# Two layers of a MetaFormer on one core: 48 tiles of the mixing normalised by GpSimd beside the experts, loads moved to the sync engine's queue, means summed in column strips

### Which function is being tuned?

```python
# layer 0: row attention with a pair bias, then graph routing and 4 experts (hidden 256)
# layer 1, mixing:
xm = mean(x, axis=2)                       # x is layer-normed per token first; (F, D)
q, k = (xm @ Wqk + bqk), split, scaled
w = softmax(einsum('bfhd,bghd->bhfg', q, k))      # 64 x 64 frames, 4 heads
v = x @ Wv + bv
out = einsum('bhfg,bgthd->bfthd', w, v) @ Wproj + bproj
# layer 1, experts: 8 experts (hidden 128), top 2, added to the tokens
```

### What does the change do?

- **Experts.** GpSimd gets new work after its four powers: for tiles 0 to 15, 16 to 31 and 32 to 47, once VectorE has taken their statistics, it computes mean and inverse deviation (nine chained operations on 128 x 16, the last a power) and normalises the 16 tiles from `X` into `TT`. SP stores each batch to `normed_rows` at groups 11, 13 and 15 of its own loop.
- **`mix_weights`.** Only the last 16 tiles are normalised here, eight each by VectorE and ScalarE, and stored in one piece. The six weight loads are issued by SP. ScalarE takes one root of a constant first, so that the root's table is loaded early. TensorE sums tiles 0 to 47 before it waits for the weights. Frame f's mean goes to row f // 4 of the 32-row strip f % 4, with `unit` slices of 32 columns. The product of Wv and Wproj moves behind the query products. The transposed weights are made twice, for both halves of the partitions, and copied once into `W2`. SP then fetches rounds 0 and 1 and issues the first four of the eight loads of x.
- **`mix_rows`.** The two DMAs of the weights are gone, and SP issues the other four loads of x after the fetches of rounds 3 and 7. ScalarE issues nothing.

The diff, cut to its core:

```diff
+MIX_T, BACK = 8, 4
+EARLY_N, EARLY_BATCH = 48, 16
 # run_experts
+        KEEP_AT = (11, 13, 15)
 ...
+                if norm is not None and g in KEEP_AT:
+                    b = KEEP_AT.index(g)
+                    sp.wait_ge(normed, (b + 1) * BATCH)
+                    sp.dma_start(XN_D[b * BATCH:(b + 1) * BATCH].rearrange("f t c -> t f c"),
+                                 TT[:, b * BATCH * C:(b + 1) * BATCH * C].rearrange("p (f c) -> p f c", c=C)).then_inc(rows_kept, 16)
                 if (g + 1) * GROUP in ends:
 ...
+                link(nc.gpsimd.memset(exponent[:, :], -0.5))
+                for lo in range(0, EARLY, BATCH):
+                    pool.wait_ge(measured, (lo + BATCH) // GROUP)
+                    link(nc.gpsimd.tensor_tensor(m, part(1), part(4), ALU.add))
 ...
+                    link(nc.gpsimd.tensor_tensor(r, r, exponent[:, :], ALU.pow))
+                    for t in range(lo, lo + BATCH):
+                        nc.gpsimd.tensor_scalar(TT[:, t * C:(t + 1) * C], X2[:, t * C:(t + 1) * C], mean[:, t:t + 1], inverse[:, t:t + 1],
+                                                ALU.subtract, ALU.mult).then_inc(normed, 1)
 # mix_weights
         @block.sync
-            for k in range(NORM):
-                sp.wait_ge(normed, (k + 1) * part // GROUP)
-                sp.wait_ge(normed_s, (k + 1) * part // GROUP)
-                sp.dma_start(XN_D[k * part:(k + 1) * part].rearrange("f t c -> t f c"),
-                             XN[:, k * part * C:(k + 1) * part * C].rearrange("p (f c) -> p f c", c=C)).then_inc(n_stored, 16)
-            sp.wait_ge(n_stored, 16 * NORM)
-        @block.scalar
             for dst, src in ((WV[:, :], A["Wv"]), (WP[:, :, :], A["Wproj"].rearrange("(h d) c -> d h c", h=LH)),
 ...
-                act.dma_start(dst, src, allow_slow_non_contiguous=True).then_inc(w_in, 16)
+                sp.dma_start(dst, src, allow_slow_non_contiguous=True).then_inc(w_in, 16)
+            sp.wait_ge(normed, 1)
+            sp.wait_ge(normed_s, 1)
+            sp.dma_start(XN_D[EARLY:].rearrange("f t c -> t f c"), XN[:, EARLY * C:].rearrange("p (f c) -> p f c", c=C)).then_inc(n_stored, 16)
+            sp.wait_ge(n_stored, 16)
+            for g in range(2):
+                fetch(sp, g, g)
+            for k in range(2):
+                bring_back(sp, k)
+        @block.scalar
+            act.wait_ge(unit_set, 1)
+            nc.scalar.activation(sm[:, 1, 0:1], unit[0:F, QUAD_ROWS - 1:QUAD_ROWS], ACT.Sqrt)
             act.wait_ge(var, 1)
-            nc.scalar.activation(tmp[:, 0, :], tmp[:, 1, :], ACT.Sqrt).then_inc(root, 1)
+            nc.scalar.activation(tmp[:, 0, late], tmp[:, 1, late], ACT.Sqrt).then_inc(root, 1)
 ...
         @block.tensor
+            def means(lo, hi):
+                for f in range(lo, hi):
+                    i, j = f // QUAD, f % QUAD
+                    last = nc.tensor.matmul(p_mean[j * QUAD_ROWS:(j + 1) * QUAD_ROWS, 0:C], unit[:, QUAD_ROWS - 1 - i:2 * QUAD_ROWS - 1 - i],
+                                            XN[:, f * C:(f + 1) * C], start=(i == 0), stop=(i == F // QUAD - 1), skip_group_check=True)
             pe.wait_ge(unit_set, 1)
+            means(0, EARLY)
             pe.wait_ge(w_in, 96)
 ...
+            pe.wait_ge(normed, 1)
+            pe.wait_ge(normed_s, 1)
+            means(EARLY, TILES).then_inc(mean_done, 1)
 # mix_rows
-            for a in range(2):
-                sp.dma_start(W2[a * F:(a + 1) * F, :], WT[:, :]).then_inc(w2_in, 16)
+            for g in range(2, N):
+                load(g, g % 2)
+                if g in (3, 7):
+                    bring_back(sp, 2 + g // 7)
-                for a in range(2):
-                    act.dma_start(X[a * F:(a + 1) * F, tiles, :],
-                                  X_D.rearrange("f (j a) c -> a f j c", a=2)[a, :, tiles, :]).then_inc(x_back[k], 16)
```

More of the change, by code:

```diff
@@ L1788, in expert_weights, with run_experts @@
     return (w1, w2, bb1, B2, w_in), load
-def run_experts(nc, sem, tag, X2, TT, G_D, experts, chunks, weights, ident, make_gates, store, ends, BN=None, grow=None):
+def run_experts(nc, sem, tag, X2, TT, G_D, experts, chunks, weights, ident, make_gates, store, ends, BN=None, grow=None, norm=None):
     with ExitStack() as ctx:
@@ L1822, in run_experts @@
         y_done, added, stored, grown = (sem(f"{tag}_{n}") for n in ("y_done", "added", "stored", "grown"))
+        if norm is not None:
+            mean, inverse, XN_D, EARLY, BATCH = norm
+            measured, normed, rows_kept, norm_chain = (sem(f"{tag}_{n}") for n in ("measured", "normed", "rows_kept", "norm_chain"))
+            exponent, square = local("minus_half", [P, BATCH]), local("mean_square", [P, BATCH])
         gates = make_gates(ctx, G, gates_made)
@@ L1875, in _ @@
             sp.wait_ge(stored, 16 * sent)
+            if norm is not None:
+                sp.wait_ge(rows_kept, 16 * EARLY // BATCH)
         @block.gpsimd
@@ L2003, in _, with mix_weights @@
             statistics(GROUPS - 1)
-def mix_weights(nc, sem, A, X, BN, XN, XN_D, mean, rstd, WT, U, CB, ident):
+def mix_weights(nc, sem, A, X, BN, XN, XN_D, mean, rstd, W2, U, CB, ident, EARLY, fetch, bring_back):
     with ExitStack() as ctx:
@@ new lines, in _ @@
+            sp.wait_ge(n_stored, 16)
[4 more added lines that the diff above has]
+        @block.scalar
+        def _(act):
+            act.wait_ge(unit_set, 1)
+            nc.scalar.activation(sm[:, 1, 0:1], unit[0:F, QUAD_ROWS - 1:QUAD_ROWS], ACT.Sqrt)
+            act.wait_ge(var, 1)
+            nc.scalar.activation(tmp[:, 0, late], tmp[:, 1, late], ACT.Sqrt).then_inc(root, 1)
+            act.wait_ge(shift_made, 1)
+            for t in range(EARLY + 1, TILES, 2):
+                last = nc.scalar.activation(XN[:, t * C:(t + 1) * C], X2[:, t * C:(t + 1) * C], ACT.Identity,
+                                            bias=shift[:, t:t + 1], scale=rstd[:, t:t + 1])
+            last.then_inc(normed_s, 1)
@@ L2054, in _ @@
             act.wait_ge(wvt_done, 1)
             nc.scalar.activation(WVT[:, :], p_wv[:, :], ACT.Copy).then_inc(wvt_out, 1)
[L2057 to L2062, removed]
+            act.wait_ge(shifted, 1)
@@ L2142, in _ @@
             last.then_inc(qk_done, 1)
+            pe.wait_ge(wvt_out, 1)
+            for h in range(LH):
+                last = nc.tensor.matmul(p_u[:, h * C:(h + 1) * C], WVT[:, h * C:(h + 1) * C], WP[:, h, :], start=True, stop=True)
+            last.then_inc(u_done, 1)
             pe.wait_ge(qk_out, 1)
@@ L2147, in _, with mix_rows @@
             pe.wait_ge(prob, 1)
-            for h in range(LH):
-                last = nc.tensor.transpose(p_mean[0:F, h * F:(h + 1) * F], SCO[:, h, :], ident[0:F, 0:F])
+            for a in range(2):
+                for h in range(LH):
+                    last = nc.tensor.matmul(p_mean[a * F:(a + 1) * F, h * F:(h + 1) * F], SCO[:, h, :], ident[0:F, 0:F], start=True, stop=True)
             last.then_inc(wt_done, 1)
-def mix_rows(nc, sem, X, BN, XN_D, X_D, ident, WT, U, CB):
-    TG = 8
+def mix_rows(nc, sem, X, BN, X_D, ident, W2, U, CB, XG, loaded, fetch, bring_back, x_back):
+    TG = MIX_T
     N = T // TG
@@ L2202, in _ @@
         def _(act):
-            for k in range(BACK):
-                tiles = slice(k * TILES // BACK, (k + 1) * TILES // BACK)
-                for a in range(2):
-                    act.dma_start(X[a * F:(a + 1) * F, tiles, :],
-                                  X_D.rearrange("f (j a) c -> a f j c", a=2)[a, :, tiles, :]).then_inc(x_back[k], 16)
             def mixed_out(g, u):
@@ L2290, in _ @@
             pe.sem_inc(added, 2)
-            pe.wait_ge(w2_in, 32)
             mix(0, 0, 0)
```

110 lines of the change are left out of this document (53 added, 57 removed).

### What does the profiler show before the change?

The page is one execution under the profiler, slowest core; times in us unless marked ns, Lnnn a source line. Parts: engine busy times, 40 slices in busy tenths (PEclk is TensorE's granted clock), DMA queues, the critical chain, the costliest instruction groups (busy, mean ns, idle before and its releaser), DMA issues. The chain is left out here.

```text
span 1837.9 us, 32910 instructions
## 1 busy us (share of the span) xinstructions
PE 1413.4 (77%) x11350; PEld 1069.9 (58%) x11350; DVE 1319.8 (72%) x2882; ACT 849.0 (46%) x2486; POOL 787.8 (43%) x711
## 2 busy tenths in 40 slices
PE   0003402999999965989889897899997598799998
PEld 0003402888888854667767675467777454457777
DVE  6989986888888867879999887576555144564544
ACT  1402551999999973124544413544423122643330
POOL 0267943666666634777777777100000000740000
PEclk9999999999999988999999998999998799999999
DMA  9000000000000011100000010222223710044454
GB/s 350 32 1 4 1 0 1 2 0 0 0 0 0 0 25 20 9 9 9 9 8 8 8 9 5 86 78 93 94 93 98 157 46 24 23 187 164 149 194 143
DMA packets 74008, 98.35 MB, mean 54 GB/s; under 512 B 17680, under 2 KB 62144, under 8 KB 67648
## 3 DMA queue, kind: packets, MB, share of 16 engines
q1 hardware_dynamic: 53600, 88.77, 14.3%
q0 software_dynamic: 9984, 3.21, 2.2%
q10 hardware_dynamic: 10336, 5.25, 1.4%
HBM read 83.23 MB, written 13.84 MB: 53 GB/s over the span
## 5 line engine op out<-in xcount | busy, mean ns | idle before, releaser
L1125 POOL DMA_INDIRECT sb_ge_gs<-source_rows,sb_ge_idx x288 | 294.6, 1023 | 87.8 <-issue 86.8
L1898 ACT ACTIVATE sb_x_ht<-x_pu,sb_x_b 128x512 f32<-128x512 f32 x256 | 175.0, 687 | 234.1 <-PE x_pu L1908 233.8
L1928 PEld LDWEIGHTS x_py<-sb_x_w,sb_x_ht 128*128 128x128 f32 x2048 | 243.9, 192 | 44.3 <-issue 34.5
L1928 PE MATMUL x_py<-sb_x_w,sb_x_ht 128*128 128x128 f32 x2048 | 252.9, 278 | 3.2 <-DVE sb_x_ht L1970 2.1
L1908 PE MATMUL x_pu<-sb_TT,sb_x_w 128*128 128x512 f32 x512 | 241.6, 603 | 8.0 <-ACT sb_x_ht L1898 5.0
L1556 PE MATMUL acc<-sb_ge_b,sb_ge_ol 128*128 128x320 f32 x576 | 190.1, 467 | 18.1 <-DVE sb_ge_b L1337 18.1
L201 POOL TENSOR_TENSOR sb_bias<-sb_PB,sb_TT 128x1024 f32<-128x1024 f32 x64 | 151.5, 2368 | 122.0 <-DVE sb_logits L244 122.0
L281 ACT ACTIVATE sb_probs<-sb_logits,sb_neg_max 128x128 f32<-128x128 f32 x512 | 197.7, 399 | 0.0
L1970 DVE TENSOR_TENSOR sb_x_ht<-sb_x_ht,sb_x_wide 128x512 f32<-128x512 f32 x256 | 164.5, 685 | 5.6 <-DMA sb_x_wide<-gate_rows 4.8
L869 POOL TENSOR_SCALAR sb_t_xn<-sb_X,sb_st 128x128 f32<-128x128 f32 x32 | 26.3, 828 | 311.2 <-DVEq L902 306.7
L1977 DVE TENSOR_TENSOR sb_X<-x_py,sb_X 128x128 f32<-128x128 f32 x128 | 37.1, 290 | 157.6 <-PE x_py L1928 157.6
(11 more groups left out here) (412 smaller groups left out, 3212.6 us busy)
## 6 DMA issues: line engine op xcount, KB each, us to landing
sb_x_wide<-gate_rows SPq DMA_DIRECT2D x45, 1024.0 KB, 6.9
sb_ge_gs<-source_rows,sb_ge_idx POOLq DMA_INDIRECT x288, 2.4
sb_z<-in_L_conv_z SPq DMA_DIRECT2D x1, 4096.0 KB, 20.7
sb_TT<-in_L_conv_mask SPq DMA_DIRECT2D x1, 4096.0 KB, 43.1
normed_rows<-sb_TT SPq DMA_DIRECT2D x4, 1024.0 KB, 6.8
sb_mr_xg<-normed_rows SPq DMA_DIRECT2D x32, 128.0 KB, 2.6
sb_X<-x_rows ACTq DMA_DIRECT2D x8, 512.0 KB, 10.9
x_rows<-sb_X SPq DMA_DIRECT2D x3, 1024.0 KB, 5.7
```

Of the source, the lines that this page charges most:

```text
L1125: pool.indirect_dma_start(GS[:, j, k, :], None, SRC_T, bass.IndirectOffsetOnAxis(ap=IDX[:, j, k:k + 1], axis=0))\
L1898: nc.scalar.activation(HT[:, g % SLOTS, c, :], PU[n % NU][:, :], ACT.Gelu, bias=bb1[:, c:c + 1]).then_inc(hidden, 1)
L1928: last = nc.tensor.matmul(PY[k][:, 0:C], HT[:, g % SLOTS, c, k * P:(k + 1) * P], w2[:, c, :], start=False, stop=(c == NCH - 1))
```

### How long did it take before?

| | |
|---|---|
| three runs | 1838.15, 1845.57, 1849.01 us (median 1845.57) |
| the profiled execution | 1839.61 us; its span 1837.9 us |
| TensorE busy | 1413.4 us (77%), mean granted clock 0.964 |
| VectorE busy | 1319.8 us (72%) |
| ScalarE busy | 849.0 us (46%) |
| GpSimd busy | 787.8 us (43%) |
| DMA | 98.35 MB, mean 54 GB/s |

### Faster or slower?

Faster: a run takes 1.4% less time than it did.

The changed kernel took 1819.47 us (median of 4 runs, 1816.83 to 1820.45) against 1845.82 us: a ratio of 0.9862 with a 95% interval of 0.9846 to 0.9878. That is 26.4 us faster; the forecast of 1812 us was 7.5 us too low, and the range 1800 to 1827 holds the result.

A forecast was written before the change was run, and what follows sets the result against it. It took a chain of waits over some 64 us, in `mix_weights` and early `mix_rows`, as the bound. Terms -17.0 + 0.7 - 9.0 - 6.0 + 0.5 = -30.8 us gave 1808.8 or 1814.8; forecast 1812 us, range 1800 to 1827.

The forecast's parts named there:

- Experts, +0.5: Experts: 48 tiles on GpSimd slow VectorE's products in groups 13 and 14, costing 0.5 us (bounds 0 and 1.1).
- 0.7 us a tile: Experts: assumed GpSimd time per normalised tile, between 0.40 and 1.10 us; last batch ends near 1389 us.
- my worst bound: Experts: GpSimd's last batch ends at 1395.8 us at the latest, its store landing by 1401.
- The 0.40 us: Experts: GpSimd's time per tile while VectorE rests, read as 6.00/15 from the profile.
- the 2.9 us on VectorE's side: Experts: by the skill's exclusive-lock rule VectorE's products wait for GpSimd tiles, sum 2.9 us higher; not followed.
- Means, -17.0: `mix_weights`: early tiles and four column strips end the means at 1414.8 instead of 1431.83, -17.0 us (bounds -19, -9).
- half-clock price of 0.058: `mix_weights`: assumed us per mean pass in strips at half clock, against 0.029 at full clock and 0.129 before.
- Chain, +0.7: `mix_weights`, means to weights: 9.3 us remain, plus 0.6 for doubled transposes and 0.1 for a 128-row mean tile.
- at half clock they could cost 3 us more: `mix_weights`, means to weights: some 3.0 us of TensorE work there could take 3 us longer at half clock.
- SP, nothing: End of `mix_weights`: SP's store, fetches and x loads end at 1422.9, 2 us before the weights, costing nothing; rival 0.15.
- Weight copy, -9.0: `WT` to first product of `mix_rows`: without the DMA copy, 9.6 us become a 0.6 us stage crossing, -9.0 us.
- ScalarE free of issuing, -6.0: Start of `mix_rows`: without x loads on ScalarE, first to third product shortens by 6.0 us.

The follow-up runs named there:

- before_again: The kernel before, without an edit, timed and profiled again: 1846.37 us, ratio 1.0002.
- e1: Changed kernel with no tiles on GpSimd; all 64 normalised in `mix_weights` and stored in four pieces: 1824.60 us, ratio 0.9910 to the kernel before.
- e5: Changed kernel with 32 tiles on GpSimd instead of 48, 32 late ones on ScalarE and VectorE: 1821.27 us, ratio 0.9868 to the kernel before.
- e3: Changed kernel with the means summed in one range of 64 rows instead of four strips, early start kept: 1823.75 us, ratio 0.9898 to the kernel before.
- c1: Changed kernel with fillers (identity transposes into an unread bank) in TensorE's waits of `mix_weights`: 1816.21 us, ratio 0.9849 to the kernel before.
- e4: Changed kernel with the doubled weights copied by two DMAs again and transposed only once: 1816.87 us, ratio 0.9856 to the kernel before.
- after_again: The changed kernel, without an edit, timed and profiled again: 1815.22 us, ratio 0.9847 to the kernel before.
- v1: Changed kernel with TensorE's late means before Wv's transposes, bias and Wv-Wproj products behind the scores, all x loads in `mix_rows`: 1811.11 us, ratio 0.9820 to the kernel before.

### Why was the prediction right, step by step?

The fair partner is before_again, whose experts had the same two drops: its profiled run took 1846.13 us, those of the changed kernel 1820.45 and 1819.75, 25.7 and 26.4 us less, as the medians say.

- *Experts, +0.5: measured +0.5, by another route, so the size was luck.* From the start of GpSimd's last old power to TensorE's last product 120.39 and 120.38 us pass, against 120.31 and 120.30 before: VectorE's products (668, 682 and 892 ns at least, in the median and at most; in this stage of before 694 at most) cost TensorE 0.08 us. The other 0.4 is the stage's end: 3.55 us to the next stage instead of 3.16, and 3.16 and 3.13 in e1 and e5, which have no third batch. My 0.7 us a tile was too low; the last batch took 16.68/16 = 1.04 us each and ended beyond my worst bound, 3.3 us before the last store of x leaves. The 0.40 us at the bottom of my range was read from another operation of the same shape (L1887, some 0.44 us each where they follow each other); the row attention of before has the very form that the tiles use, L190, 64 times at 0.78 to 0.82 us. On the Trainium skill's exclusive lock (SBUF — State Buffer, section SBUF: two separate sides) the trace agrees for GpSimd, whose tiles go from 0.79 to 2.00 us; the 2.9 us on VectorE's side did not come.
- *Means, -17.0: measured -17.4 and -17.0.* In strips 0.047 us a pass early and 0.060 late, about the half-clock price of 0.058. e3 shares it out: starting early brings 9.6 us (28.35 to 18.78), the strips 7.8.
- *Chain, +0.7: the step that failed, +3.2.* I kept "at half clock they could cost 3 us more" as a bound; it came in four profiles of five. At 1.00 the step was right: 9.66 us in c1, 10.15 in e3 (1.00 for most of it), against 10.0. The 3.0 us of TensorE's work in this chain were misread as well: its four rows before are 0.28, 2.10, 0.77 and 0.63 us, 3.8 together. Both profiled executions of the changed kernel were the slowest of their runs (1820.45 and 1819.75 us, the fastest 1816.83 and 1814.10), so what the chain did in the others is not known.
- *SP, nothing: right, but near.* It ended 19.0 us after the stage's start (forecast 19.5) and 4.4 us before the weights. With more to store it does bind: e1 and e5.
- *Weight copy, -9.0: measured -8.4* (1.16 us of crossing, not 0.6); taken back alone in e4 it cost 7.1 us in the profile and nothing in the time.
- *ScalarE free of issuing, -6.0: -6.4 and -4.1.* The Trainium skill's "usually small" (DMA: Bandwidth & Descriptors, section Issuing engines are not separate DMA queues) does not describe this place: 15.98 us of ScalarE, and 13.15 us of path once nothing else covers it.

The first profile sums to +0.5 - 17.4 + 3.2 - 8.4 - 6.4 = -28.5 us, the second to -25.9; the medians say -26.4. The 2.8 us that the first profile lost beside its sum lie where the prediction has no term: 0.6 in the experts' clock, and 2.2 behind the third product, 1.6 of them before the second experts' first weighted product (155.2 us against 153.5 in before_again and after_again). From the end of `mix_rows` the granted clock was 0.84 there over some 76 us, against 0.91 in the other two. Nine of the twelve profiles with the change, variants included, have this longer stretch (154.9 to 155.7 us), the other three and both of before have 153.2 to 153.6; whether the change brings it is open. Of the 7.5 us by which 1812 was too low, 4.4 are the sum's (30.8 - 26.4), 2.5 of them the chain's (3.2 instead of 0.7); the others come from its starting point: I went between 1808.8 and 1814.8, and the one by the median was the better, since the first profile of before was the run without drops.

### What carries over to other kernels?

Several waits that lie side by side don't have prices that add up: taking one away uncovers the next (here 13 us of issuing under 9 us of DMA), so undo each part alone before giving it credit. A chain that became short and full of pauses may have to be priced at half clock; try the work that nobody waits for in its waits, as v1 does (means 4 us earlier, chain 11.26 us). And profile the kernel before twice, because one execution can be the lucky one.

### What did the runs show that was not expected?

- Waits of TensorE of 0.25 to 1.4 and 2.66 us in the experts were followed in eleven profiles by two stretches of some 3 to 7 us at 0.50, and the stage took 250.2 to 252.3 us; in e3 by one, and 247.4; in the first profile of before by none, and 246.4.
- Fillers in the chain went with a clock of 1.00 in two profiles of three (9.66 us each, 11.01 in the third), and each time with a drop some 370 us later, worth 3 to 4 us.
- One store of 2 MB took 10 us until the fetches behind it could leave (e5), against 6.8 us for 1 MB before.
